# First attention: row normalising moved, the head sums masked by a broadcast, another order in its last steps, one block with the plan, and 52 unread products in each plan

### Which function is being tuned?

```python
mod = (_silu(L0_c) @ L0_wmod).reshape(8, 6, 1, -1)          # sa, ca, ga, sb, cb, gb
h = _layernorm(x) * (1 + ca) + sa
q, k, v = split(h @ Wqkv.T)                                 # 16 heads of 16
q, k = elu(q) + 1, elu(k) + 1
kv = einsum('bnhd,bnhm->bhdm', k, v); k_sum = k.sum(axis=1)
out = einsum('bnhd,bhdm->bnhm', q, kv) / (einsum('bnhd,bhd->bnh', q, k_sum) + 1e-6)[..., None]
x = x + ga * (out @ Wproj.T + bproj)
h = _layernorm(x) * (1 + cb) + sb
assign = argmax(h @ centroids.T, axis=1); order = argsort(assign)
# each token: layernorm(h)*ln_g[e] + ln_b[e] -> w1[e] -> relu -> w2[e], weighted by sigmoid(best score)
x = x + gb * ffn(h)
# second layer: attention over the 16 heads of one token, then an FFN whose tokens are
# chosen by expert capacity (top_k per expert), again by a plan
```

### Which lines change?

- `norm_rows` goes from after `add_attention` to after the last `phi_k`, just ahead of `mask_kv`; `stats_sum` and `gather_sum` move up by one place.
- `mask_kv` multiplies the head sums as tensor by broadcast tensor instead of tensor by scalar.
- Steps 10 and 11 get an order of their own on VectorE, ScalarE and TensorE. TensorE has 10 unread products ahead of `turn_o` (in step 11 ahead of `turn_h`) and 5 ahead of `project` (and ahead of `score`).
- For the last two batches h is turned in banks 0 and 1 instead of 4 and 5 and copied to `fq` instead of `oT`; GpSimd's gated h goes to `n3` instead of back into `h3`, and needs only h, not the normalised rows. `norm_h` of the last batch no longer waits for GpSimd's sum of the batch before. VectorE's half of the last sum (`add_last`) goes to GpSimd.
- The attention's five programs become functions and are called at the head of the second block, so no block ends between the attention and the plan; the plan waits for the scores by semaphores.
- The unread products in each plan go from 32 to 52.

Core of the diff, indentation aside:

```diff
-        def batch_steps(stages):
-            for s in range(B + LAG_H):
-                for lag, stage in stages:
+        def batch_steps(stages, last_stages=None):
+            for s in range(B + AFTER_H):
+                for lag, stage in last_stages if last_stages and s >= B + AFTER_O - 1 else stages:
...
 # vector: mask_kv, norm_h
-                        last = eng.tensor_scalar(kvm[c][:, P:PW], head_of, ps[2 + c][:, P:P + 1], None, ALU.mult)
+                    last = eng.tensor_tensor(kvm[c][:, P:PW], head_of, ps[2 + c][:, P:P + 1].broadcast_to([P, PH]), ALU.mult)
...
                     eng.wait_ge(ev["rs2"], b + 1)
+                if b == B - 1:
+                    eng.wait_ge(ev["gh"], b)
+                    eng.wait_ge(ev["hTT"], b)
+                    eng.wait_ge(ev["n2"], b)
+                else:
                     wait_some(eng, ev["gx"], b)
...
-                batch_steps([(LAG_O, divide), (LAG_H, norm_h), (LAG_N, turn_mean), (LAG_N, first_mods), (LAG_QKV, phi_q), (LAG_QKV, second_mods),
-                             (LAG_QKV, phi_k(0)), (LAG_QKV, phi_k(1)), (LAG_H, stats_h), (LAG_O, add_attention), (LAG_H, norm_rows),
-                             (LAG_QKV, phi_k(2)), (LAG_O, stats_sum), (LAG_QKV, phi_k(3)), (LAG_O, gather_sum), (LAG_QKV, mask_kv),
-                             (LAG_STAT, stats_x), (LAG_H, add_last)])
+            batch_steps([(AFTER_O, divide), (AFTER_H, norm_h), (AFTER_N, turn_mean), (AFTER_N, first_mods), (AFTER_QKV, phi_q), (AFTER_QKV, second_mods),
+                         (AFTER_QKV, phi_k(0)), (AFTER_QKV, phi_k(1)), (AFTER_H, stats_h), (AFTER_O, add_attention), (AFTER_O, stats_sum),
+                         (AFTER_QKV, phi_k(2)), (AFTER_O, gather_sum), (AFTER_QKV, phi_k(3)), (AFTER_H, norm_rows), (AFTER_QKV, mask_kv),
+                         (AFTER_STAT, stats_x)],
+                        [(AFTER_O, divide), (AFTER_H, norm_h), (AFTER_H, stats_h), (AFTER_O, add_attention), (AFTER_O, stats_sum),
+                         (AFTER_O, gather_sum), (AFTER_H, norm_rows)])
...
 # gpsimd: add_h
-                    eng.wait_ge(ev["n2"], b + 1)
-                    eng.wait_ge(ev["hTT"], b + 1)
-                    h = h3[:, 0:tiles, :]
-                    eng.tensor_tensor(h, h, bc_mid(modbc[:, b, 3, :], tiles), ALU.mult).then_inc(ev["gh"], 1)
+                late = b >= B - 2
+                if late:
+                    eng.wait_ge(ev["h"], 2 * b + 2)
+                    eng.wait_ge(ev["gx"], b)
+                else:
+                    eng.wait_ge(ev["n2"], b + 1)
+                    eng.wait_ge(ev["hTT"], b + 1)
+                gated = n3 if late else h3
+                eng.tensor_tensor(gated, h3, bc_mid(modbc[:, b, 3, :], TB), ALU.mult).then_inc(ev["gh"], 1)
...
 # scalar: copy_hT and the last order
-                    eng.wait_ge(ev["pr"], batches(b + 2))
-                    eng.activation(oT.rearrange("p c n -> p (c n)"), psall[:, 4 * 512:6 * 512], ACT.Copy).then_inc(ev["hTc"], 1)
+                if b >= B - 2:
+                    eng.wait_ge(ev["aff"], b)
+                    eng.activation(fq, psall[:, 0:2 * 512], ACT.Copy).then_inc(ev["hTc"], 1)
+                else:
+                    eng.wait_ge(ev["pr"], b + 2)
+                    eng.activation(o0T.rearrange("p c n -> p (c n)"), psall[:, 4 * 512:6 * 512], ACT.Copy).then_inc(ev["hTc"], 1)
...
+                        [(AFTER_O, copy_oT), (AFTER_H, lambda b: rstd_h(b) if b < B - 1 else None), (AFTER_H, copy_hT),
+                         (AFTER_H, lambda b: rstd_h(b) if b == B - 1 else None), (AFTER_O, rstd_of(2, lambda b: b + 1)), (AFTER_H, keep_scores)])
...
 # tensor: turn_h and the last order
-                    eng.wait_ge(ev["pa"], batches(b + 2))
-                    turn(h3, 4, b, "h", "hTT", 2)
+                if b >= B - 2:
+                    eng.wait_ge(ev["key"], b)
+                    turn(h3, 0, b, "h", "hTT", 2)
+                else:
+                    eng.wait_ge(ev["pa"], b + 2)
+                    turn(h3, 4, b, "h", "hTT", 2)
...
+            def idle(times):
+                return lambda b: hold_clock(eng, times, ps[2][:, 0:P])
+            def idle_last(times):
+                return lambda b: hold_clock(eng, times, ps[2][:, 0:P]) if b == B - 1 else None
...
+                        [(AFTER_O, idle(10)), (AFTER_O, turn_o), (AFTER_O, idle(5)), (AFTER_O, project), (AFTER_H, idle_last(10)), (AFTER_H, turn_h),
+                         (AFTER_H, idle(5)), (AFTER_H, score)])
...
 # plan
         def plan0_sync(eng):
+            eng.wait_ge(ev["aff"], B)
             eng.dma_start(whi[:, :], a["w2"]).then_inc(s_w2, 16)
+            eng.wait_ge(s_fin, 16 * (2 + 2 * B))
             eng.dma_start(g0T, a["ln_gT"]).then_inc(s_bias, 16)
...
         def plan0_vector(eng):
             ch = Chain(eng, "s_vp")
+            eng.wait_ge(ev["key"], B)
...
-            hold_clock(eng, 32)
+            hold_clock(eng, 52)
             invert_pe(eng, 0).then_inc(p_inv, 1)
...
-                hold_clock(eng, 32)
+                hold_clock(eng, 52)
                 invert_pe(eng, 1).then_inc(p_inv, 1)
```

More of the change, by code:

```diff
@@ L247, in two_layer_kernel @@
         h3 = cv(TB * D).rearrange("p (k d) -> p k d", d=D)
-        oT = cv(C * S).rearrange("p (c n) -> p c n", c=C)
+        o0T = cv(C * S).rearrange("p (c n) -> p c n", c=C)
         PH = P // HD
@@ new lines, in attn0_vector, with moments, gather_moments, stats_x @@
+        def attn0_vector(eng):
+            ch = Chain(eng, "s_va")
+            eng.memset(zeros, 0.0).then_inc(s_z, 1)
+            ch.put(eng.memset(eps_t[:, :], LN_EPS))
+            ch.put(eng.memset(vs[:, :], 1.0))
+            eng.wait_ge(s_e, 1)
+            ch.do(eng.tensor_scalar(sgm, sgm, 1.0, None, ALU.add))
+            ch.do(eng.reciprocal(sgm, sgm))
+            eng.tensor_tensor(cT, cT, sgm, ALU.mult).then_inc(s_sc, 1)
+            def moments(which, tiles):
+                for k, ap in enumerate(tiles):
+                    last = eng.bn_stats(stat_sets[which - 1][0][:, 6 * k:6 * k + 6], ap)
+                ch.put(last)
+            def gather_moments(which):
+                st_, mv_, _ = stat_sets[which - 1]
+                ch.sync()
+                for k in range(TB):
+                    last = eng.bn_aggr(mv_[:, 2 * k:2 * k + 2], st_[:, 6 * k:6 * k + 6])
+                last.then_inc(ev[f"mv{which}"], 1)
+            def stats_x(b):
+                eng.wait_ge(s_x if b else s_x0, 16)
+                wait_some(eng, ev["n"], b)
+                moments(1, [x3[:, b * TB + k, :] for k in range(TB)])
+                gather_moments(1)
+            def turn_mean(b):
+                _, mv_, rs_ = stat_sets[0]
+                eng.wait_ge(ev["rs1"], b + 1)
+                mean = mv_.rearrange("p (k s) -> p k s", s=2)[:, :, 0]
+                eng.scalar_tensor_tensor(neg_mean, mean, -1.0, rs_, ALU.mult, ALU.mult).then_inc(ev["mv1"], 1)
+            def first_mods(b):
+                if b == 0:
+                    keep_mod_cols(eng, 0)
+                    bound_gates(eng, ch, 0)
+                    eng.wait_ge(s_cst, 16)
+            def second_mods(b):
+                if b == 0:
+                    keep_mod_cols(eng, 1)
+            def phi_q(b):
+                eng.wait_ge(ev["eq"], b + 1)
+                eng.scalar_tensor_tensor(fq, fq, 1.0, psall[:, 2 * 512:4 * 512], ALU.min, ALU.add).then_inc(ev["phiq"], 1)
+            def phi_k(k):
+                def stage(b):
+                    eng.wait_ge(ev["ek"], b * TB + (k + 1))
+                    eng.scalar_tensor_tensor(fk3[:, k, :], fk3[:, k, :], 1.0, ps[k % 2][:, 0:D], ALU.min, ALU.add).then_inc(ev["phik"], 1)
+                return stage
+            def mask_kv(b):
+                eng.wait_ge(ev["kvo"], b + 1)
+                wait_some(eng, ev["att"], b)
+                for c in range(C):
+                    eng.tensor_tensor(kvm[c][:, 0:P], ps[2 + c][:, 0:P], blocks, ALU.mult)
+                    last = eng.tensor_tensor(kvm[c][:, P:PW], head_of, ps[2 + c][:, P:P + 1].broadcast_to([P, PH]), ALU.mult)
+                last.then_inc(ev["kvm"], 1)
+            def divide(b):
+                eng.wait_ge(ev["att"], b + 1)
+                att = b_att.rearrange("p k (c n) -> p c k n", c=C)
+                dens = den_sb.rearrange("p (k c h) -> p c k h", k=TB, c=C)
+                out = fk.rearrange("p (k c h d) -> p c k h d", k=TB, c=C, d=HD)
+                for c in range(C):
+                    last = eng.tensor_scalar(dens[:, c], att[:, c, :, P:PW], ATT_EPS, None, ALU.add)
+                ch.do(last)
+                ch.do(eng.reciprocal(den_sb, den_sb))
+                for c in range(C):
+                    last = eng.tensor_tensor(out[:, c], att[:, c, :, 0:P].rearrange("p k (h d) -> p k h d", d=HD),
+                                             dens[:, c].unsqueeze(3).broadcast_to([P, TB, PH, HD]), ALU.mult)
+                last.then_inc(ev["o"], 1)
+            def add_attention(b):
```

(132 more changed lines are left out.)

424 lines of the change are left out of this document (120 added, 304 removed).

### What did one profiled run look like?

How to read it: one execution, slowest core, us unless ns; L and a number is a source line. 1 busy time by engine, 2 the same in 40 slices (tenths; PEclk the granted TensorE clock), 3 DMA queues, 4 the chain that set the end, 5 groups by cost and what they waited for, 6 DMA issues and landing times. The chain is left out here.

```text
span 1139.2 us, 28346 instructions
## 1 busy us (share of the span) xinstructions
PE 980.4 (86%) x10387; PEld 839.4 (74%) x10388; DVE 647.1 (57%) x1460; ACT 466.9 (41%) x1238; POOL 389.3 (34%) x343
## 2 busy tenths in 40 slices
PE   6989999758999999999998889999776326999996
PEld 3567766648899999999976777777665225899996
DVE  3377677565344444444430688889985568144442
ACT  2654444210344444444435767776642100122221
POOL 0533333321222222222121555555552001355552
PEclk9999899766999999999998999999955556899998
DMA  9864611137522222222035566666412610344441
GB/s 322 285 235 127 188 54 38 37 111 297 171 91 87 83 89 89 91 84 88 29 73 92 109 126 136 132 129 127 103 52 66 266 57 0 102 141 133 139 140 35
DMA packets 132280, 135.45 MB, mean 119 GB/s; under 512 B 73788, under 2 KB 122046, under 8 KB 130644
## 3 DMA queue, kind: packets, MB, share of 16 engines
q1 hardware_dynamic: 120948, 90.80, 28.7%
q0 software_dynamic: 11232, 43.27, 12.0%
HBM read 96.21 MB, written 44.77 MB: 124 GB/s over the span
## 5 line engine op out<-in xcount | busy, mean ns | idle before, releaser
L925 PE MATMUL psall<-rows 128*128 128x128 f32 x1872 | 221.9, 275 | 2.2 <-DVE rows L979 2.2
L925 PEld LDWEIGHTS psall<-rows 128*128 128x128 f32 x1872 | 215.3, 192 | 2.7 <-issue 2.6
L892 POOL DMA_INDIRECT x<-ffn_rows,tok_i x78 | 82.2, 1053 | 180.3 <-DVE rows L998 141.7
L937 PE MATMUL psall<-whi,rows 128*128 x624 | 141.0, 379 | 0.0
L979 DVE COPY rows<-wlo 128x2048 f32 (+1 forms) x78 | 74.9, 961 | 108.8 <-PE psall L925 107.2
L937 PEld LDWEIGHTS psall<-whi,rows 128*128 128x128 f32 x624 | 115.7, 190 | 14.1
L1223 DVE STREAM_TRANSPOSE whi<-whi 32x512 f32<-32x512 f32 x128 | 89.8, 701 | 9.1 <-POOL whi L1189 7.7
L1038 ACT ACTIVATE rows<-psall,rows 128x128 f32<-128x128 f32 x312 | 84.9, 383 | 9.5 <-PE psall L925 5.9
L1295 ACT ACTIVATE whi<-psall 32x512 f32<-32x512 f32 x128 | 75.2, 588 | 28.3 <-PE psall L1409 24.5
L897 POOL DMA_INDIRECT attn_rows<-rows,tok_i x39 | 39.5, 1013 | 120.4 <-DVE rows L1011 120.4
L1179 POOL TENSOR_TENSOR whi<-whi,cst 128x512 f32<-128x512 f32 x32 | 40.7, 1271 | 96.6 <-ACT whi L1295 96.6
(11 more groups left out here) (215 smaller groups left out, 1825.1 us busy)
## 6 DMA issues: line engine op xcount, KB each, us to landing
ffn_rows<-mod_rows SPq DMA_DIRECT2D x2, 4096.0 KB
wlo<-in_W SPq DMA_DIRECT2D x2, 4096.0 KB, 17.4
whi<-mod_rows SPq DMA_DIRECT2D x4, 1024.0 KB, 14.6
ffn_rows<-rows SPq DMA_DIRECT2D x8, 512.0 KB
ffn_rows<-x SPq DMA_DIRECT2D x8, 512.0 KB
wlo<-attn_rows SPq DMA_DIRECT2D x32, 128.0 KB, 3.7
v_turn<-wlo SPq DMA_DIRECT2D x32, 128.0 KB, 3.6
wlo<-v_turn SPq DMA_DIRECT2D x32, 128.0 KB, 4.1
```

Of the source, the lines that this page charges most:

```text
L892: eng.indirect_dma_start(xin[j % DEEP], None, src_d, bass.IndirectOffsetOnAxis(tok_i[:, j:j + 1].bitcast(U32), 0), bounds_check=T, oob_is_ ...
L925: last = eng.matmul(b_up[t.par][f // 4][:, (f % 4) * P:(f % 4 + 1) * P], w_now[:, c, f * P:(f + 1) * P], inT[t.par][:, c * P:(c + 1) * P], ...
L937: last = eng.matmul(b_dn[t.par][:, 0:D], hidT[t.par][:, f * P:(f + 1) * P], w_down[:, bass.ds(e, 1), f, :].rearrange("p o n -> p (o n)"), ...
```

### How long did it take before?

| what | us |
|---|---|
| median of 3 runs | 1130.86 |
| the profiled execution: its time / its span | 1141.27 / 1139.2 |
| PE (TensorE matmul) busy | 980.4 |
| DVE (VectorE) busy | 647.1 |
| ACT (ScalarE) busy | 466.9 |
| POOL (GpSimd) busy | 389.3 |
| last scores of the first attention stored (start) | 251.8 |
| first instruction of the first plan (start) | 252.9 |
| first gather of the first expert stage (start) | 284.7 |

### What was expected?

The first attention's last steps wait on a VectorE and GpSimd chain, TensorE largely at half clock; each plan waits for 64 inverting products. Attention 14 plus plans 15 gives 29 us less, so 1102 us, range 1092 to 1117.

### Did it help?

Faster: a run takes 3.3% less time than it did.

The change took the kernel from 1130.81 us (median of 6 runs, 1125.27 to 1136.25) to 1094.39 us (median of 6 runs, 1093.38 to 1096.28). The ratio is 0.9669, with a 95% interval of 0.9639 to 0.9699: 36.4 us less by the medians. The forecast of 1102 us, range 1092 to 1117, held it; the gain was larger than the 29 us that were summed, and its largest part came from where the forecast put one or two microseconds.

What follows compares the result with a forecast made beforehand.

Steps and rivals of the forecast that it cites:

- The broadcast mask changes nothing: First attention: the mask as tensor by broadcast tensor was given no effect on the time.
- One or two microseconds may come from the steady steps: First attention, steady steps: a possible gain of one or two microseconds, within about 14 us for the attention.
- Late rows free 2.3 us there, and the clock gives 6 us in the last steps: Last attention steps: normalising later frees some 2.3 us; products at full instead of half clock give 6 us less.
- The 3.22 us wait of the last batch for GpSimd: Last batch of the first attention: VectorE no longer waits 3.22 us for GpSimd's sum.
- The joined block removes 1.2 us: Between attention and plan: joining the blocks removes some 1.2 us of crossing.
- The inverting products hold the full clock and each plan gives 8 us: Both plans: 64 inverting products at full clock, chance 0.7; first ends 8 us sooner, second gives 7 to 8.
- 12 products in a microsecond: Plans: 40 added instructions at this rate take 3.3 us, nearly closing the gap; inverting products go at 11 or 12.
- The rival of the forecast, half clock in the inverting products: Plans: full clock, given 0.7, does not hold; most of 15 us is lost and the time is near 1114.
- the reordering would slow every step: Attention: GpSimd's sums and turning held, about 3 us in each of eight steps, some 1150 us; slower given 0.03.

Runs made afterwards that it cites:

- GpSimd's sum later: Kernel before, VectorE's order kept, GpSimd's sum of x and the gated bias put behind its gated sum of h: 1146.45 us, ratio 1.0103.

### Why was the forecast right in its range and wrong in its parts?

**The main cause.** The largest part of the gain, 17.4 of 36.4 us, came from ending a hold-up between VectorE and GpSimd in every step of the first attention, and it takes two parts of the change at once. Before, VectorE's four normalised rows, ahead of the last keys, took 3.97 us instead of 1.38 beside GpSimd's sum, and TensorE stood still for 2.1 us in each middle step. Moved behind the keys, the rows free TensorE, but GpSimd's next two operations move along and meet the mask of the head sums. The tensor-by-scalar mask is held up by them (1.34 and 2.30 us for 0.22 us of work); the broadcast form is not (0.16 us). Measured: late rows alone 1142.59 us (ratio 1.0086); broadcast mask alone 1130.97 (0.9986); both 1113.82 (0.9835), 17.4 us less than before; the whole change with the old mask 1124.85, against 1094.39 with the new one. The rest is the last steps (in the traces the last two batches took 32.9 us with late rows and broadcast mask alone and 22.0 with the whole change, 10.9 less) and the 20 more unread products in each plan (8.4 us by the traces, 15.7 by the medians with and without them). 17.4 + 10.9 + 8.4 = 36.7, against 36.4 measured; as one term is from medians and two are from single traces, this closes the account only roughly.

The Trainium skill, page "SBUF — State Buffer", section "SBUF: two separate sides", has VectorE and GpSimd share a port pair under "an exclusive lock, not a bandwidth split": the one that starts first keeps it for its whole instruction, and VectorE needs it for operations in a two-port mode or, against a GpSimd operation that reads SBUF, with two SBUF inputs. The traces agree with the lock: the four held-up operations of the mask in the two kernels with the old form (late rows alone; GpSimd's sum later) end within 0.05 us of the end of a GpSimd instruction that had started before them, and the broadcast form, with one input in SBUF and one in PSUM, is not held. The old form has one input in SBUF and its scalar in PSUM; which condition caught it, no run here shows.

**"The broadcast mask changes nothing."** Wrong, and the failed step of the forecast. It put the mask at nothing without a reason; in the old order its small operation took 0.22 us, up to 0.51 beside GpSimd. It is worth nothing alone and 30.5 us in the changed kernel, since the same change moves GpSimd's work onto it. The late rows without it, on the kernel before, are a loss of 0.9%.

**"One or two microseconds may come from the steady steps."** Mis-sized. Middle steps went from 24.1 us at full clock to 21.87: 2.2 us in each of five, 11 us, more where the clock fell behind the gap (26.1 to 27.5 us a step). The step looked at was the last full one; the same gap stood in all of them.

**"Late rows free 2.3 us there, and the clock gives 6 us in the last steps."** Right in kind. The wait ahead of the sum of keys and values fell from 2.94 to 0.70 us in the last full step, and the last two batches behind it took 10.6 us less. Without the unread products the last scores came 3.7 us later in the trace, with the clock at 0.50 in two stretches, so these hold part of the clock; 1.9 us of it came back in the plan. How the other 7 us divide among the order of the last steps, the other banks and GpSimd's shorter waits was not tested. The 3.22 us wait of the last batch for GpSimd is gone, as forecast.

**"The joined block removes 1.2 us."** Not seen in the sum. Before, the plan began 1.2 us after the last scores; after, 2.1 us, as VectorE was still in the last normalised rows, 3.52 us beside GpSimd's sum. The crossing itself is gone: with the unread products of the last steps left out, those rows ended with the scores, and the plan began 0.23 us after them.

**"The inverting products hold the full clock and each plan gives 8 us."** The mechanism was right: 7.27 us in both plans against 13.91 and 13.48, and with 32 unread products 12.18 and 13.51 again. The size was off by the rate. The forecast took 12 products in a microsecond from counts in windows of 1 us, which count a product in every window that it touches; at full clock the 64 ran at 8.8 in a microsecond. So they took 7.27 us where 5.3 to 5.8 were forecast, and the 20 more unread ones added 5.6 us in the first plan and 4.5 in the second where 3.3 were forecast, which is more than the gap. The second plan gave 6.3 us. In the first, the inverting ended 4.5 us sooner after the last scores: 6.6 us shorter, but begun 0.9 us later because the plan was, and 1.3 us later because TensorE was still in the unread products when VectorE's first quarter was ready. The first product of the expert stage came 4.6 us sooner (32.86 against 37.48 us after the last scores), and the second copy of expert weights 3.2. Between the two, the first 32 products of the first tile took 5.03 us instead of 3.74, at half clock. The first copy of expert weights waited 4.35 us for bias loads behind 8 MB of weights, but with the bias loads moved ahead of the weights the first product came 1.9 us later and not sooner, so that wait did not set the start.

**The sum.** 29 us forecast, 36.4 measured, inside the range, and that is in part luck: the middle steps gave far more than the one or two microseconds, the two plans 9.5 instead of 15 and the joined block nothing, and these misses went opposite ways. The rival of the forecast, half clock in the inverting products, did not come about. The other, that the reordering would slow every step, came true for the late rows alone, by another path: what GpSimd held up was the mask, not the turning of h. No chance was given to a hold-up of the mask.

### What carries over to other kernels?

When a VectorE operation between SBUF operands takes far longer in some places than in others, lay GpSimd's lines beside it: if the long ones end where a GpSimd instruction ends, move them or change their form, and then look at what GpSimd's work will meet next, however small. Price a small operation by the wait that it can be caught in, not by its own length. A pause of 2 to 4 us on TensorE can cost twice, as a gap and as half clock behind it. Filling it with unread products paid in the two plans (8.4 us by the traces); eight of them in the gap of every attention step did not show in the time (1127.96 against 1130.75 us). Take a rate from a duration and a count (64 products in 7.27 us), not from the count of a short window. And before a late load is blamed, look whether the next product waited for it.

### What the chip showed

- An operation on 128 x 8 elements with its scalar in PSUM was held up to the end of GpSimd's instruction (1.34 and 2.30 us instead of 0.22). The same product as tensor by broadcast tensor, with one operand in SBUF and one in PSUM, took 0.16 us beside the GpSimd instruction that had held the first for 1.34.
- A VectorE operation between SBUF operands in the plan shows the same: the first of four equal ones took 3.31 us beside GpSimd's product and the other three 1.21.
- With 52 unread products ahead and no pause, the inverting products had the full clock for all of their 7.27 us. With 32 ahead and a pause of 3.14 us, in the changed kernel, the granted clock was 1.00 through the pause and in the window from 236 us, after the products had begun at 235.2, and 0.50 from 238 us. Finding the full clock was not enough to keep it. Before, the clock fell at the end of the pause of 4.13 us, the products began at half clock at 269.5 and ran back to back at 0.50 for 13.91 us; it was 0.81 in the window from 286 us and 1.00 from 287 us, in the unread products behind them.
- A pause of about 2 us in TensorE's work was followed by half clock in some middle steps and not in others of the same execution (before, 0.50 from 109 and from 137 us, 1.00 throughout from 160 to 210 us). What decides it was not tested.
